# Mixture routing in a gated cross-attention block: logits computed transposed and turned back, row statistics reordered

## What was changed

The context is loaded in four parts instead of two. Eight fp32 matmuls hold the 128x8 gate matrix stationary and move 512 context columns each, which gives transposed logits (8 partitions x 512); ScalarE copies each from PSUM into SBUF ahead of its other work, and TensorE turns each by four transposes of 8x128, two chunks behind. On VectorE, `a_choose` comes before the second part of the statistics, and the second offsets come after `a_places`.

```diff
-        ctx_loaded = [sem("ctx_loaded0"), sem("ctx_loaded1")]
+        ctx_loaded = [sem(f"ctx_loaded{n}") for n in range(4)]
+        a_logitT_ready = sem("a_logitT_ready")
+        a_logitT_copied = sem("a_logitT_copied")
...
+        logitT = [w[0:E8, :, :].rearrange("p a n -> p (a n)")[:, 0:2 * H].bitcast(F32) for w in (wgu_u, wdn)]
...
             for part, (first, last) in enumerate(STATS):
-                sp.dma_start(ctx_half[part], ctxT_d[:, part * H:(part + 1) * H]).then_inc(ctx_loaded[part], 16)
+                for q in range(2):
+                    sp.dma_start(ctx_half[part][:, q * H // 2:(q + 1) * H // 2],
+                                 ctxT_d[:, (2 * part + q) * H // 2:(2 * part + q + 1) * H // 2])\
+                      .then_inc(ctx_loaded[2 * part + q], 16)
                 t = slice(first * JT, last * JT)
                 sp.dma_start(x_sb[:, t, :], x_dram[:, t, :]).then_inc(x_part_loaded[part], 16)
...
+            for n in range(NC):
+                act.wait_ge(a_logitT_ready, n + 1)
+                act.activation(logitT[n // 4][:, (n % 4) * CT:(n % 4 + 1) * CT], ps4[0:E8, n % 4, :], ACT.Copy)\
+                   .then_inc(a_logitT_copied, 1)
             act.wait_ge(iota_ready, 1)
             act.activation(iota_rep, iota_col.unsqueeze(2).to_broadcast([P, P, NT]), ACT.Copy)\
                .then_inc(iota_rep_ready, 1)
...
             a_norm_stats(0)
-            a_norm_stats(1)
             a_offsets(0)
             dve.wait_ge(const_ready, N_CONST)
             a_choose()
+            a_norm_stats(1)
+            a_places()
             a_offsets(1)
-            a_places()
             a_digits()
...
             pe.wait_ge(wg_loaded, 32)
-            for half in range(2):
-                pe.wait_ge(ctx_loaded[half], 16)
-                for t in range(NT // 2):
-                    n = half * NT // 2 + t
-                    last = pe.matmul(ps_out[:, n * E8:(n + 1) * E8], ctx_half[half][:, t * P:(t + 1) * P],
-                                     wg_f32[:, :], start=True, stop=True)
-            last.then_inc(a_logit_ready, 1)
-
+            def logits_T(n):
+                pe.wait_ge(ctx_loaded[n // 2], 16)
+                at_least(pe, a_logitT_copied, n - 3)
+                pe.matmul(ps4[0:E8, n % 4, :], wg_f32[:, :], ctx_half[n // 4][:, (n % 4) * CT:(n % 4 + 1) * CT],
+                          start=True, stop=True).then_inc(a_logitT_ready, 1)
+
+            def logits(n):
+                pe.wait_ge(a_logitT_copied, n + 1)
+                for j in range(JT):
+                    t = n * JT + j
+                    last = pe.transpose(ps_out[:, t * E8:(t + 1) * E8],
+                                        logitT[n // 4][:, (n % 4) * CT + j * P:(n % 4) * CT + (j + 1) * P],
+                                        ident[0:E8, 0:E8])
+                return last
+
+            for n in range(NC):
+                logits_T(n)
+                if n == 1:
+                    pe.wait_ge(const_ready, 6)
+                if n >= 2:
+                    logits(n - 2)
+            logits(NC - 2)
+            logits(NC - 1).then_inc(a_logit_ready, 1)
             pe.wait_ge(const_ready, N_CONST)
+
             pe.wait_ge(a_chosen_ready, 1)
```

## The computation

```python
def _L0_xattn_ref(x, context, Wg, bg, W1, b1, W2, b2):      # E = 8, K = 2, d = 128, f = 512
    logits = jnp.einsum('bsd,de->bse', context, Wg) + bg
    scores_topk, idx_topk = jax.lax.top_k(logits, K)
    weights = jax.nn.softmax(scores_topk, axis=-1)
    combine = jnp.sum(jax.nn.one_hot(idx_topk, E, dtype=weights.dtype) * weights[..., None], axis=-2)
    h = jax.nn.relu(jnp.einsum('bsd,edf->bsef', x, W1) + b1)
    y = jnp.einsum('bsef,efd->bsed', h, W2) + b2
    return jnp.einsum('bsed,bse->bsd', y, combine)
...
x = x + jnp.tanh(g_xattn[0]) * _L0_xattn_ref(_layernorm(x, axis=-1), ctx_1024, ...)
```

## The kernel as it stood

| what | value |
| --- | --- |
| time, median of 3 runs | 951.32 us (951.08 to 954.56) |
| the profiled execution: time, span | 950.69 us, 948.6 us |
| mean granted TensorE clock | 0.887 |
| second half of the logits on TensorE | 14.66 to 21.63 us |
| `a_choose` on VectorE, first to last instruction | 22.91 to 30.59 us |
| `a_places` on VectorE, first to last instruction | 31.36 to 42.04 us |
| list of slots ready (`slot_token`) | 60.27 us |
| last store of normalised rows issued, first gather issued | 50.4 us, 61.20 us |
| first tile's rows in TensorE | 78.75 us |

### Its profile

The page is one execution under the profiler, slowest core; times in us unless marked ns, Lnnn a source line. Parts: engine busy times, 40 slices in busy tenths (PEclk is TensorE's granted clock), DMA queues, the critical chain, the costliest instruction groups (busy, mean ns, idle before and its releaser), DMA issues.

```text
span 948.6 us, 18849 instructions
## 1 busy us (share of the span) xinstructions
PE 738.5 (78%) x6268; PEld 447.7 (47%) x6268; DVE 654.0 (69%) x1379; ACT 511.4 (54%) x936; POOL 422.0 (44%) x411
## 2 busy tenths in 40 slices
PE   5045998991498797898797799699789979986493
PEld 5034777771133235434633643553365355444371
DVE  4972887762575778588689778858967886873622
ACT  2724776661352465466565656456555655754442
POOL 5546686623452561282185157128415713522012
PEclk9999999997598798798899999869978988997567
DMA  8324442341000000010010010001001000000000
GB/s 312 132 48 125 140 124 77 80 61 50 23 0 1 21 15 2 1 34 1 13 29 7 2 31 14 0 11 30 3 0 30 14 0 11 12 1 12 1 1 23
DMA packets 33362, 35.34 MB, mean 37 GB/s; under 512 B 5680, under 2 KB 27440, under 8 KB 32528
## 3 DMA queue, kind: packets, MB, share of 16 engines
q1 hardware_dynamic: 28752, 25.15, 8.8%
q0 software_dynamic: 4544, 9.32, 4.5%
HBM read 25.15 MB, written 9.31 MB: 36 GB/s over the span
## 4 chain that ended last, share of the span: by engine, by line
PE 37%; issue 23%; DVE 20%; POOL 10%; ACT 5%; DMA 3%; SPq 0%; ACTq 0%; DVEq 0%; POOLq 0%; another core or an unknown queue 0%
PE ps L1552 7%; PE ps L1553 6%; PE ps L1554 6%; POOL b_al L632 4%; PE ps L1701 3%; PE ps_out L1552 2%; POOL stage L691 2%; POOL w L697 2%; DVE b_su L1373 2%; PE ps_out L1783 2%; PE ps_out L1553 2%; PE ps_out L1554 2%; DVE stage L1235 2%; ACT stage L834 2%; DVE x_sb L1279 2%
## 5 line engine op out<-in xcount | busy, mean ns | idle before, releaser
L632 POOL TENSOR_TENSOR b_al<-b_act,b_ah 128x512 f16<-128x512 f32 x136 | 159.0, 1169 | 202.2 <-ACT b_ah L861 187.3
L1373 DVE TENSOR_TENSOR b_su<-ps,b_silu 128x512 f32<-128x512 f32 x136 | 93.5, 687 | 57.3 <-PE ps L1701 29.5
L855 ACT ACTIVATE b_silu<-ps 128x512 f32<-128x512 f32 x136 | 80.1, 590 | 83.7 <-PE ps L1554 75.8
L861 ACT ACTIVATE b_ah<-b_act 128x512 f16<-128x512 f32 x136 | 85.0, 625 | 65.3 <-DVE b_act L1376 65.2
L668 POOL DMA_INDIRECT a_rows<-x_rows,slot_token x78 | 95.8, 1228 | 52.4 <-issue 17.4
L697 POOL TENSOR_TENSOR w<-w 128x512 f16<-128x512 f32 x32 | 36.8, 1154 | 175.8 <-ACT w L905 175.8
L1376 DVE TENSOR_TENSOR b_act<-ps,b_su 128x512 f32<-128x512 f32 x136 | 94.1, 692 | 5.6 <-POOL b_al L632 0.8
L815 ACT ACTIVATE a_r<-ps,b1T 128x256 f32<-128x256 f32 x156 | 61.3, 475 | 21.6 <-PE ps L1554 17.2
L691 POOL DMA_INDIRECT stage<-y_slots,idx_now x64 | 66.3, 1035 | 13.5 <-issue 9.7
L1783 PEld LDWEIGHTS ps_out<-cbuf,w 128*64 128x64 f32 x1024 | 65.4, 157 | 11.3 <-issue 6.8
L1783 PE MATMUL ps_out<-cbuf,w 128*64 128x18 f32 x1024 | 68.7, 226 | 0.0
(11 more groups left out here) (310 smaller groups left out, 1985.8 us busy)
## 6 DMA issues: line engine op xcount, KB each, us to landing
y_slots<-a_y SPq DMA_DIRECT2D x39, 128.0 KB, 1.9
stage<-a_w SPq DMA_DIRECT2D x2, 1024.0 KB, 11.2
x_rows<-a_rows SPq DMA_DIRECT2D x8, 256.0 KB, 2.3
cxC_f<-ctxT SPq DMA_DIRECT2D x8, 256.0 KB, 2.8
out<-a_r SPq DMA_DIRECT2D x8, 256.0 KB, 2.3
a_rows<-x_rows,slot_token POOLq DMA_INDIRECT x78
a_r<-ctxT SPq DMA_DIRECT2D x1, 1024.0 KB, 6.0
cbuf<-ctxT SPq DMA_DIRECT2D x1, 1024.0 KB, 10.2
```

The source lines that it names most:

```text
L632: pool.tensor_tensor(b_al[:, e % (LAG + 1), :], b_act[:, e % 2, :], b_ah[:, e % (LAG + 1), :], ALU.subtract).then_inc(b_al_ready, 1)
L855: act.activation(b_silu[:, e % 2, :], ps4[:, e % 2, :], ACT.Silu, scale=1.0 / WSCALE)\
L861: act.activation(b_ah[:, e % (LAG + 1), :], b_act[:, e % 2, :], ACT.Copy).then_inc(b_ah_ready, 1)
L1373: TT(b_su[:, e % 2, :], ps4[:, 2 + e % 2, :], b_silu[:, e % 2, :], ALU.mult).then_inc(b_u_used, 1)
```

## Forecast, written ahead of the run

VectorE's order of work was taken to set the end. A loss of 1 us, a gain of up to 2.6 and a cost of 0 to 1.5 summed to near -0.5: 950.5 us, range 946.5 to 955.0.

## Timing with the edit

Slower: a run takes 0.57% more time than it did.

The changed kernel takes 956.74 us (median of 6 runs, 955.65 to 960.8) against 951.76 us for the kernel before (6 runs). The ratio is 1.0057, 95% interval 1.0033 to 1.0081: slower by some 5 us. The profiled execution took 956.81 us with a span of 954.9 us; that of the kernel before took 950.69, so between the two executions whose instants are compared here lie 6.1 us.

What follows compares the result with a forecast made beforehand.

Steps and rivals of the forecast that it cites:

- The logits and the choice: TensorE and VectorE: logits ready about 19.2 us, choice 7.6 us, places from 32.4 instead of 31.36, a loss of 1 us.
- the 1.2 GHz level: TensorE's fp32 matmuls for the logits: 512 moved columns take 1.71 us at 1.2 GHz and 0.85 at 2.4.
- The quiet GpSimd: VectorE's places: rows 0 to 2 normalised sooner, so GpSimd is quiet during the places, a gain of up to 2.6 us.
- The step that failed: Row stores: late second offsets push the last rows' stores to about the first gather, a cost of 0 to 1.5 us.
- a shift of the chain: Choice, places, list of slots, gathers, tiles wait in a chain; shifting it moves the end about one for one.
- The rival that the prediction named: TensorE stays at 1.2 GHz, logits need 21 us from 6, places begin 9 us later: 958 us; slower by over 0.5%: 0.13.

## Looking back

### Why the prediction was wrong

The prediction was 950.5 us, with a range of 946.5 to 955.0; the kernel takes 956.74, slower by 0.57%. The main cause is the new order on VectorE. It moves the statistics behind the choice of experts, and so delays the stores of the normalised rows and the 23 small loads (biases and broadcast rows) queued behind them by 6 us, onto the first gathers. By itself the other half of the change, the transposed logits, costs nothing: with the old order put back and the new logits kept the kernel took 949.84 us, ratio to the kernel before 0.9975 (0.9955 to 0.9995).

**The logits and the choice.** The prediction had the logits ready at 19.2 us and the places begin at 32.4, a loss of 1 us. They were ready at 17.94, and the places began at 29.41, 1.95 us earlier than before. The choice took 5.9 us instead of the 7.6 it was reckoned at, with GpSimd idle beside it; in the kernel before two of its instructions had taken 1.37 and 1.26 us instead of 0.42 beside two low parts. TensorE's pace was close to the forecast: the first fp32 instructions, of 512 columns each, start 0.85 us apart, the pace at which loads of 128 columns took 0.217 us each in the kernel before and which the forecast called the 1.2 GHz level, and after some 3 us of streaming a pair of them takes 1.02 us with its overlap. The record of the granted clock reads 1.00 in all of this, so it does not show this change of pace.

**The quiet GpSimd.** The prediction counted up to 2.6 us for places undisturbed by GpSimd. The scan that opens the places did run undisturbed, a copy in 0.23 us where it had taken 1.20, but only because the low parts of the rows (what fp16 rounding left, made on GpSimd) came later. They then met the end of the places and the one-hot comparisons behind them: two of these took 3.24 and 3.27 us against 2.28. Of a lead of 3.6 us at the end of the places, 0.7 was left at the list of slots. A run of the kernel before, with its small loads moved ahead of its stores, agrees that low parts slow VectorE: there was none from 29.0 to 49.3 us, the same copy took 0.23 us, and the list of slots was ready 4.8 us sooner.

**The step that failed** is "The late second offsets push the stores of the last rows to about the moment of the first gather: a cost of 0 to 1.5"; the cost came to 5.0. The first rows were normalised sooner on ScalarE, as the prediction had it (from 20.89 us instead of 23.03), but they were not stored sooner. Two things were not read from the program. First, GpSimd works in order, and its second power (the -1/2 power of the second part of the statistics) stands ahead of the first low part; so all stores were late, the first by 6.6 us (34.26 against 27.68). Second, the stores were not the last thing on their queue. 23 small loads stand behind them; they went out at 56.42 to 66.63 us instead of 50.45 to 60.07, beside the first gathers (from 60.50). The time from the first gather's issue to its rows in TensorE grew from 17.6 to 22.6 us. That 5.0, less the 0.7 by which the gather was earlier, is the 4.36 us by which the tiles started late: most of the loss, which is 5.0 us in the medians and 6.1 between the two profiled executions. The sum also took every wait behind the places as fixed, so that a shift of the chain would move the end one for one; this wait was not.

**That the small loads hold the gathers is shown, not only argued.** With these loads moved behind the first results, and stores, slots and gathers left at their times, the rows were in TensorE 6.3 us after the gather's issue instead of 22.6. (That run as a whole was slower, 961.73 us, as the small loads then held up the tiles: a weight load queued behind them kept ScalarE waiting for 16.5 us.) With the loads moved ahead of the stores the changed kernel took 950.85 us (ratio 0.9994, 0.9967 to 1.0021), though its stores were then 8 us later still. So the late stores are not the cause by themselves. Nor are the weight loads that follow on the same queue: they went out at 66.90 us before and 66.67 after, and with the small loads ahead of the stores they went out at 71.71, beside the gather, which still took only 8.0 us from issue to TensorE. Whether they lengthen a wait that the small loads have begun, no run isolates. The Trainium skill, page "DMA: Bandwidth & Descriptors", section "Issuing engines are not separate DMA queues", states that DMAs started by different engines run on the same 16 DMA engines and interleave. The traces agree that they share: gathers issued by GpSimd took 22.6 us beside small loads issued by SyncE, and 6.3 without them. Why the small loads are so slow, 15.1 us to landing for 64 KB, no run here tells.

**The granted clock is not the cause.** Its mean fell from 0.887 to 0.850, which invites blame. Both kernels at 40 to 60 us: stretch and length, busy time of each engine (PE, weight loads, VectorE, ScalarE, GpSimd), then the granted clock, DMA share and GB/s. The kernel before:

```profile
40.00:60.00 20.00, 9.75 (x64) 9.10 (x64) 16.25 (x22) 12.43 (x16) 6.60 (x3) 1.00 0.22 56
```

and the changed kernel:

```profile
40.00:60.00 20.00, 9.78 (x64) 9.11 (x64) 16.82 (x16) 15.67 (x27) 8.56 (x6) 0.50 0.29 80
```

The same 64 matmuls keep TensorE busy for 9.75 us at a granted clock of 1.00 and 9.78 at 0.50, so before, the record of 1.00 did not mean the higher level. The record differs from 19.5 to 87.7 us, in most of which TensorE is idle. 68 us at half are 34 of 955, or 0.036 of the 0.037 by which the mean fell. And the kernel with the old order and the new logits has the low mean too, 0.849, and is not slower; nor is the changed kernel with its small loads first, 0.849 as well. The Trainium skill, page "TensorE: Matmul & The Clock Gate", section "Seeing it yourself", warns that recorded clock events on trn2 have been observed to be unreliable; these two rows bear that out.

**The rival that the prediction named** had TensorE stay at 1.2 GHz for the logits and gave 958 us. The time is near that by chance, for another reason: the logits were ready 3.7 us earlier than before.

**What stays open.** From the first tile's result to the last it takes 133.16 us after and 131.38 before; no run isolates these 1.8 us. Nor is it settled why the kernel with the old order and the new logits is faster than the kernel before by about 2 us, though its choice of experts begins at 23.30 us, no earlier than before.

### What to carry to other kernels

Where a step is moved later on one engine, follow it through every engine that works in order behind it, and through the DMA queue to its end: here a wait on GpSimd and 23 loads behind the stores turned 2 us won on VectorE into 5 us lost. A transfer queued behind a late one is late as well, and what it then collides with may be on the critical path. And the end of the chain is what counts: list of slots 0.7 us earlier, rows in TensorE 4.4 us later.

### What the runs showed of the hardware

- A few small loads can hold other transfers for long: beside 23 loads of 0.5 to 64 KB a gather needed 15.9 to 22.6 us from issue to use, without them 6.3 to 8.0 us. A row store of 256 KB queued behind them took 10.5 us to release its buffer instead of 2.4. Among the tiles a weight load queued behind them kept ScalarE waiting for 16.5 us, and a store of results kept VectorE waiting for 8.0.
- The record of the granted clock read 1.00 in the kernel before for all of the first 100 us, also from 60 to 78 us with TensorE idle; 64 matmuls took 9.75 us under it, and 9.78 under a record of 0.50 in the changed kernel.
- A VectorE copy of 128x128 took 0.23 us with no low part on GpSimd and 1.20 us in the kernel before, beside one. A one-hot comparison that began during a low part took 3.24 us. One during which a low part began took 2.28, and that low part then took 3.06 instead of some 1.2.
